# Moving one row's normalisation ahead of the next row's third block split

**Profiler page.** One profiled execution on the slowest core, in us unless ns is written; L12 is line 12 of the kernel. 1 busy time (PEld: TensorE's weight loads), 2 busy tenths in 40 slices (PEclk: granted clock), 3 DMA queues, 4 the chain that ended last, 5 costly groups with the idle time before them and its releaser, 6 DMA issues.

```text
span 1810.8 us, 18964 instructions
## 1 busy us (share of the span) xinstructions
PE 1681.6 (93%) x7600; PEld 1071.7 (59%) x7600; DVE 1027.4 (57%) x1114; ACT 816.5 (45%) x877; POOL 47.3 (3%) x85
## 2 busy tenths in 40 slices
PE   5889999999999998999999998999898988898986
PEld 1234455566777776788888863565555655565432
DVE  0022233466677776788888844665445565566345
ACT  0011233355566665677777742444334453454210
POOL 4200000000000000000000000000000000000000
PEclk9999999999999999999999999999999999999999
DMA  9999999999999897799999998899999989999996
GB/s 380 414 403 413 413 414 413 412 412 408 399 388 377 353 349 290 291 370 356 363 389 371 368 379 332 365 380 383 373 361 361 364 354 374 360 360 385 380 421 273
DMA packets 96680, 676.70 MB, mean 374 GB/s; under 512 B 11344, under 2 KB 13392, under 8 KB 14928
## 3 DMA queue, kind: packets, MB, share of 16 engines
q1 hardware_dynamic: 93152, 671.13, 92.8%
q10 hardware_dynamic: 3440, 4.36, 0.7%
HBM read 673.35 MB, written 2.10 MB: 373 GB/s over the span
## 4 chain that ended last, share of the span: by engine, by line
PE 73%; DMA 18%; DVE 5%; ACT 2%; issue 1%; DVEq 1%; SPq 1%; ACTq 0%
DMA a_ring<-a_blocks 18%; PE acc L583 17%; PE acc L585 16%; PE acc L587 16%; PE acc L595 10%; PE spare L608 5%; PE side L595 2%; PE turned L666 2%; DVE a_low L766 2%; PE turned L698 1%; ACT a_high L430 1%; PE acc L608 1%; PE turned L659 1%; DVEq L828 1%; SPq L409 0%
## 5 line engine op out<-in xcount | busy, mean ns | idle before, releaser
L766 DVE TENSOR_TENSOR a_low<-a_ring,a_high 128x1024 fp32r<-128x1024 f32 x708 | 851.0, 1226 | 413.3 <-ACT a_high L430 395.5
L430 ACT ACTIVATE a_high<-a_ring 128x1024 fp32r<-128x1024 f32 x708 | 735.8, 1057 | 539.3 <-DMA a_ring<-a_blocks 302.9
L583 PE MATMUL acc<-a_high,operand 128*128 128x512 f32 x1416 | 569.1, 402 | 27.0 <-DVE a_low L766 19.8
L585 PE MATMUL acc<-a_low,operand 128*128 128x512 f32 x1416 | 557.6, 394 | 0.0
L587 PE MATMUL acc<-a_high,operand 128*128 128x512 f32 x1416 | 557.2, 393 | 0.0
L595 PE MATMUL acc<-a_ring,raw 128*64 128x512 f32 x640 | 313.4, 625 | 64.7 <-DVE operand L782 37.3
L583 PEld LDWEIGHTS acc<-a_high,operand 128*128 128x128 f32 x1416 | 269.6, 190 | 123.2 <-DVE a_low L766 36.3
L595 PE MATMUL side<-a_ring,raw 128*64 128x512 f32 x696 | 325.8, 623 | 0.0
L587 PEld LDWEIGHTS acc<-a_high,operand 128*128 128x128 f32 x1416 | 269.3, 190 | 58.0
L585 PEld LDWEIGHTS acc<-a_low,operand 128*128 128x128 f32 x1416 | 269.7, 190 | 53.1
L595 PEld LDWEIGHTS acc<-a_ring,raw 128*64 128x64 f32 x640 | 82.3, 141 | 240.7 <-issue 138.6
(11 more groups left out here) (80 smaller groups left out, 609.8 us busy)
## 6 DMA issues: line engine op xcount, KB each, us to landing
a_ring<-a_blocks SPq DMA_DIRECT2D x638, 1024.0 KB, 8.8
x_turned<-x_cols SPq DMA_DIRECT2D x16, 128.0 KB, 14.3
raw<-x_rows ACTq DMA_DIRECT2D x4, 512.0 KB, 8.0
out<-total ACTq DMA_DIRECT2D x8, 256.0 KB, 9.4
w_all<-weights ACTq DMA_DIRECT2D x2, 64.0 KB, 19.8
bias_all<-bias ACTq DMA_DIRECT2D x1, 32.0 KB, 23.9
```

Of the source, the lines that this page charges most:

```text
L430: act.activation(a_high[:, n % HALVES, :], a_ring[:, b.slot, part], ACT.Copy).then_inc(s_high, 1)
L583: nc.tensor.matmul(acc[:, row.place, :], rounded, a_high[:, n % HALVES, part], start=first and t == 0, stop=False, skip_group_check=True)
L585: nc.tensor.matmul(acc[:, row.place, :], rounded, a_low[:, n % HALVES, part], start=False, stop=False, skip_group_check=True)
L766: nc.vector.tensor_tensor(a_low[:, n % HALVES, :], a_ring[:, b.slot, part], a_high[:, n % HALVES, :], ALU.subtract).then_inc(s_low, 1)
```

**Starting point.**

| | us |
|---|---|
| median of 3 runs | 1813.04 (1812.86 to 1813.23) |
| the profiled execution, its own time | 1812.64 |
| span of its profile | 1810.8 |
| TensorE matmul busy | 1681.6 (93%) |
| VectorE busy | 1027.4 (57%) |
| ScalarE busy | 816.5 (45%) |

**Task.**

```python
# adj: 8192 x 8192, symmetric, float32; x: 8192 x 64
def gnn(x, L, weights, bias):            # Chebyshev, K = 3
    T_prev, out = x, x @ weights[0]
    T_curr = L @ x
    out = out + T_curr @ weights[1]
    for k in range(2, 4):
        T_next = 2.0 * (L @ T_curr) - T_prev
        out = out + T_next @ weights[k]
        T_prev, T_curr = T_curr, T_next
    return out + bias

x = layernorm(x + gnn(x, adj, weights, bias))
outer = 0.01 * sum(x * (adj @ x), axis=1, keepdims=True)
x = layernorm(x + 1.0 - 0.1 * x - outer)
```

**Change tried.** The norm of the row above (`post`) and with it ScalarE's square root move from the third split block to the second item of the row. VectorE now runs `post` right behind the second half of the second block's split. ScalarE takes the square root at item 2: behind both halves of the second block and, since item 2 is a pair, ahead of rounding the third. TensorE's order stays as it was.

```diff
@@ def down3_rows(nb) @@
         row = Row(DOWN3, r, items, rows[-1] if rows else None, turn_at=1, post_at=items.index(lower[2]))
         if r < OPEN + 3:
             row.again_at, row.late_at = items.index(lower[3]) + 1, len(items) - 1
         else:
+            row.post_at = 1
             row.again_at, row.late_at = items.index(lower[2]), items.index(lower[4]) + 1
```

**Estimate beforehand.** TensorE was taken to set the third sweep's pace, the ring of loads close behind. Waits of 37 us plus 18 us of clock made 55 us at most; less 24 us for loads, 31 us remained: 1782 us, range 1764 to 1798.

**After the run.** Faster: a run takes 3.1% less time than it did.

| | before | after |
|---|---|---|
| median | 1813.05 us (4 runs, 1812.86 to 1813.23) | 1758.06 us (4 runs, 1756.79 to 1758.79) |
| span of the profile | 1810.8 us | 1755.8 us |
| TensorE matmul busy | 1681.6 us | 1664.4 us |
| wait of TensorE for VectorE's operand ahead of the transposed product, rows 7 to 15 | 37.3 us | 0 |

The ratio is 0.9693, with a 95% interval of 0.9678 to 0.9709. The kernel became 55 us faster; 31 us were forecast.

A forecast was written before the change was run, and what follows sets the result against it.

The forecast's parts named there:

- Where the wait came from: Third sweep, ahead of the transposed product: VectorE idles 10.20 us for the third block; the norm moves there, removing 37 us of waits.
- The clock term: Products behind the wait in seven rows run at granted clock 0.50; 2.6 us for each row, 18 us, comes back.
- 24 us taken off for the loads: Third sweep and closing: the ring refills less, new load waits appear at the pairs, so 24 us of the gain is lost.
- The prediction's own other number: Slices 28 to 37: loads at 367 GB/s against 413 in the first sweep have 11% of 453 us, 50 us, to give.
- the other way: Nine rows: splits of landed blocks start late behind the norm, TensorE loses about 0.8 us each, 1820 us; chance of slower 0.03.

**Why the prediction missed the size.**

**The cause of the measured gain.** In the third sweep TensorE had to wait for the normalised row of y ahead of its transposed product, because VectorE and ScalarE first handled a third block that landed late. In rows 7 to 15 it waited 37.3 us in sum, and after eight of these nine waits it ran at half its clock for some products. With the norm taken first the wait is 0, and from row 7 on its busy time for the same products is 19.7 us lower (17.2 us over the whole span, as it is 2.5 us higher ahead of row 7). These two make 57.0 us. Of that, 1.1 us went into a longer part ahead of row 7 and 0.9 us into other idle time from row 15 on, which leaves the 55.0 us between the spans.

**Where the wait came from: right.** The prediction read from the timeline that VectorE idled 10.20 us for the landing while the turned sums were there, and that the norm of 4.3 us would end some five us ahead of the end of the pairs. Measured in the same row: it ends at 1476.0, the pairs at 1481.3. The move of ScalarE's square root was named as part of it and is needed: with VectorE's norm moved and the root left where it was, VectorE stood idle for 8.07 us in the middle of the norm, TensorE still waited 17.7 us in sum, and the kernel took 1782.2 us.

**The clock term: right, and 2 us low.** The prediction put it at 18 us, from seven rows whose products took 0.85 instead of 0.43 us from start to start at a granted clock of 0.50, half of 2.4 GHz. It was eight rows and 19.7 us: in row 8, behind a wait of 2.29 us, all transposed products but the first pair ran at half too. With nothing moved and TensorE's waits filled by products with zeros, the kernel took 1796.2 us against 1812.4 us, and the clock behind the filled waits was 1.00. That agrees with the Trainium skill, "TensorE: Matmul & The Clock Gate", part 1, by which the throttled state is the default and activity releases it.

**The step that failed: 24 us taken off for the loads.** The prediction held 55 us to be the most, and then said that the ring would refill less without the wait, that new waits for loads would appear at the pairs, and that the closing (row 15 and what follows it) would begin with less in hand. Nothing of this came. In rows 7 to 14 the changed kernel's TensorE is busy 383.95 of 384.3 us and waits for no load. From the start of row 15 to the end its waits for loads sum to 11.9 us where they were 11.8, and that part is 5.7 us shorter; the wait and the clock of row 15 alone would have made 6.6.

No row carried the 24 us. The prediction's own other number spoke against it: at the 413 GB/s of the first sweep the loads had 50 us to give in slices 28 to 37, almost as much as TensorE asked for. Even that rate was a bound from below, as a rate once seen is not a ceiling. The page before itself has 421 GB/s in its 39th slice; at that rate slices 28 to 37 had 58 us to give, more than the 55 asked for. The third sweep now has slices of 421 GB/s too. The Trainium skill, "DMA: Bandwidth & Descriptors", section Bandwidth, gives 425 GB/s for the largest transfer measured there on one core; the 421 of this trace is close to it.

How near the loads are was then measured. With 198 of TensorE's products left out of rows 7 to 15 (45 us of its work) the changed kernel took 1753.2 us, only 5 us less, and rows 7 to 14 stopped at 377.0 us with a DMA share of 1.00. So the loads' floor lay 7 us under TensorE's 384.3, and the deduction should have been about zero, not 24. The slowdown that the prediction named as the other way, to 1820 us by splits that start late, did not show either: the longest wait of TensorE for a split in the third sweep is 0.2 us.

**What was half right in it.** The ring's stock matters. With six slots instead of seven the changed kernel took 1785.2 us, rows 7 to 14 took 403.2 us, and TensorE had 12.4 us of idle time there. The waits came at split blocks and the turned product, and hardly at the pairs (0.6 us). With seven slots the first half of row 13's third block was split 1.4 us before TensorE needed it. The prediction had the right danger but never reckoned whether seven slots meet it: landing against need, in the order of after, could have been read for one row from the old timeline. There the third block landed at 1513.4:

```profile
1513.40 2.00 ACT L430 ACTIVATE a_high<-a_ring 128x1024 fp32r<-128x1024 f32 x2 [10.37 <-DMA a_ring<-a_blocks]
```

Its first half was split at 1515.7, and the pairs ended at 1515.1. With 1.7 us for the transposed product behind them, 1.1 us are in hand. The reckoning has to take in the blocks behind it as well: with six slots the third block of this row was in time and the fourth was late.

**What to carry to other kernels.**

When a wait goes from the pace-setting engine, its worth is the wait plus the clock lost behind it, where the rows show one; take something off for another resource only by a number, here the bytes of the stretch over the best rate seen in any slice, and the landing of the next load against the time at which it will be needed. Move the whole chain of an operation: the square root left in its old place on a second engine kept 25 of 55 us away. Once two resources lie within 2% of each other (384 and 377 us here), the next saving on one of them alone is worth little.

**What the runs showed of the hardware that was not expected.**

- Products with a matrix of zeros keep TensorE's clock up: behind 26 of them in 5.78 us the granted clock is 1.00, and so it is in each of the eight rows that had them.
- The half clock did not follow every wait, and it did not always begin with the first product. With VectorE's norm moved alone, six waits of 0.92 to 2.43 us were followed by a granted clock of 1.00. Behind 2.62 and 3.08 us the first product took 0.64 and 0.68 us, and later ones 1.06. In the kernel before, the first product took 0.98 us and the next 1.06 behind the 2.29 us of row 8, and 1.11 to 1.12 us behind the waits of 3.39 to 6.16 us. A wait of 2.29 us at half and one of 2.43 us at full clock mean that its length alone does not decide it.
- GpSimd's small operation on `total` took 1.31 us in rows 7 to 15 of the kernel before and takes 0.41 us in rows 8 to 15 after the change, where it comes while VectorE is not splitting (in row 7, where it comes 0.16 us into a split, it still takes 1.32 us):

```profile
1521.29 1.32 POOL L559 TENSOR_SCALAR total<-raw 128x256 f32<-128x256 f32 x1 [60.60 <-DVE operand L782]
```

```profile
1476.12 0.41 POOL L560 TENSOR_SCALAR total<-raw 128x256 f32<-128x256 f32 x1 [52.48 <-DVE operand L783]
```

Before, VectorE's split (two halves, 2.55 us from 1521.12) had begun 0.17 us ahead of it. The 0.90 us more are about what was left of that half (1.06 us). It costs nothing here, as GpSimd is off the chain. This agrees with the Trainium skill, "SBUF — State Buffer", section "SBUF: two separate sides", which describes a pair of ports that VectorE and GpSimd hold by turns for whole instructions.
